# Multiplying a table of ones into an unused bank while TensorE waits

**Profiler page.** One profiled execution on the slowest core, in us unless ns is written; L12 is line 12 of the kernel. 1 busy time (PEld: TensorE's weight loads), 2 busy tenths in 40 slices (PEclk: granted clock), 3 DMA queues, 4 the chain that ended last, 5 costly groups with the idle time before them and its releaser, 6 DMA issues. The chain is left out here.

```text
span 2393.2 us, 48146 instructions
## 1 busy us (share of the span) xinstructions
PE 2047.1 (86%) x17661; PEld 1737.5 (73%) x17662; DVE 1053.8 (44%) x2434; ACT 790.3 (33%) x1414; POOL 715.3 (30%) x1020
## 2 busy tenths in 40 slices
PE   6999985997696988999985999983999986699993
PEld 4777773996475986767763899972776865599993
DVE  4654545222554334645556222216564546522223
ACT  1341432443112321440431444434252241133334
POOL 3242323342101003232432344432243141334442
PEclk9999995999796998999985999995999996699997
DMA  4222207112004002212325211112323125111114
GB/s 125 47 46 46 47 20 219 32 39 63 19 0 150 18 3 41 36 32 46 55 61 176 89 39 39 38 43 70 50 49 54 22 46 172 55 40 39 39 39 135
DMA packets 64312, 142.38 MB, mean 59 GB/s; under 512 B 23957, under 2 KB 48393, under 8 KB 62888
## 3 DMA queue, kind: packets, MB, share of 16 engines
q0 software_dynamic: 36448, 75.22, 13.9%
q1 hardware_dynamic: 27720, 65.17, 9.0%
HBM read 83.92 MB, written 25.07 MB: 46 GB/s over the span
## 5 line engine op out<-in xcount | busy, mean ns | idle before, releaser
L1303 PE MATMUL pH_f<-xT_f,own_f 96*128 96x128 f32 (+3 forms) x3840 | 489.1, 284 | 2.2 <-DVE xT_f L1380 2.2
L1303 PEld LDWEIGHTS pH_f<-xT_f,own_f 96*128 96x128 f32 (+1 forms) x3840 | 472.9, 194 | 3.8 <-DVE xT_f L1380 3.8
L521 DVE TENSOR_REDUCE nm_a<-banks_a 98x2 f32<-98x392 f32 x576 | 298.7, 560 | 171.2 <-PE banks_a L670 171.0
L1313 PE MATMUL pY_f<-w,hT_f 128*128 (+1 forms) x2112 | 370.5, 326 | 3.3 <-DVE y_f L1392 2.3
L1313 PEld LDWEIGHTS pY_f<-w,hT_f 128*128 128x128 f32 (+1 forms) x2112 | 340.4, 186 | 4.5 <-issue 4.5
L466 ACT ACTIVATE pr_a<-banks_a 98x784 f32<-98x784 f32 x288 | 235.5, 819 | 278.9 <-PE banks_a L713 178.0
L1352 ACT ACTIVATE hT_f<-pH_f 128x384 f32<-128x384 f32 (+1 forms) x336 | 165.3, 492 | 477.1 <-PE pH_f L1303 477.1
L1269 POOL DMA_INDIRECT expert_rows_out<-y_f,dst x144 | 142.2, 987 | 432.0 <-DVE y_f L1392 423.2
L670 PE MATMUL banks_a<-ka_a,qa_a 48*98 48x196 f32 x2304 | 253.0, 337 | 13.3 <-DVE nm_a L521 12.2
L697 PE MATMUL banks_a<-qa_a,ka_a 49*98 49x196 f32 x2304 | 228.5, 333 | 5.2 <-ACT pr_a L466 3.9
L670 PEld LDWEIGHTS banks_a<-ka_a,qa_a 48*98 48x98 f32 x2304 | 178.1, 161 | 66.1 <-DVE nm_a L521 50.3
(11 more groups left out here) (213 smaller groups left out, 2306.3 us busy)
## 6 DMA issues: line engine op xcount, KB each, us to landing
w<-in_L_w_dram SPq DMA_DIRECT2D x6, 4608.0 KB
qa_a<-bias_a POOLq DMA_DIRECT2D x144, 98.0 KB
got_f<-expert_rows_out SPq DMA_DIRECT2D x40, 294.0 KB
qa_a<-qk_a POOLq DMA_DIRECT2D x72, 98.0 KB
ka_a<-qk_a POOLq DMA_DIRECT2D x72, 98.0 KB
expert_rows_in<-xn POOLq DMA_DIRECT2D x12, 588.0 KB, 29.4
inv_a<-inverses POOLq DMA_DIRECT2D x132, 52.1 KB, 2.1
rel<-in_L_rel_dram SPq DMA_DIRECT2D x3, 1792.0 KB
```

Of the source, the lines that this page charges most:

```text
L521: dve.tensor_reduce(nm[:, g % 2, hh, j], banks[0:T, score_bank(u, hh), 0:DUO].rearrange("p (t k) -> p t k", t=2), AX.X, ALU.max, negate=Tr ...
L1303: ins = pe.matmul(pH[:, k % 2, g, j * rows:(j + 1) * rows], own[0:kk, k % 2, kt, f:f + P], xT[0:kk, k % 2, kt], start=kt == 0, stop=kt == 1)
L1313: ins = pe.matmul(pY[:, t * C:(t + 1) * C], hT[:, k % 2, j, t * r:(t + 1) * r], w2[:, bass.ds(e * (KF * C) + j * C, C)], start=j == 0, sto ...
```

**Timings so far.**

| what | before |
|---|---|
| time, median of 3 executions | 2395.89 us (2394.19 to 2408.5) |
| profiled execution: its own time, span | 2395.0 us, 2393.2 us |
| mean granted TensorE clock | 0.909 |
| TensorE busy (matmul) | 2047.1 us, 86% |
| VectorE, ScalarE, GpSimd busy | 44%, 33%, 30% |
| TensorE waiting for VectorE's normed tile, attention (L642) | 61.3 us in 3 waits |
| TensorE waiting for GpSimd's one-hot tables, routing's map (L897) | 44.6 us in 22 waits |
| TensorE waiting for VectorE's normed tile, Fourier (L1492) | 34.5 us in 1 wait |
| TensorE waiting for gathered rows, experts (L1292) | 31.1 us in 29 waits |
| TensorE waiting for VectorE's normed tile, routing (L857) | 23.1 us in 3 waits |

**Computes.**

```python
def layer(x, l):                       # x: 16 x 14 x 14 x 192
    h = norm(x)
    x = x + (fourier_mixer(h) if l == 1 else attention(h))
    h = norm(x)
    gate, picked = top_k(softmax(h @ Wg), picks[l])
    for n in range(picks[l]):
        hidden = func[l](h @ W1[picked[n]] + b1[picked[n]])
        x = x + gate[n] * (hidden @ W2[picked[n]] + b2[picked[n]])
    return x
```

**Modification.** TensorE gets multiplications of the table of ones by itself (128 x 128 by 128 columns) into a bank that nothing reads at that time: 20 at the head of an attention stage (not the first layer's), 18 at the head of a routing by token, 2 after each group of its map, 10 after the map's last transpose, 22 at the head of an expert stage once the weights are there, 35 in the middle of the collecting (not the last layer's), 18 at the head of the Fourier stage. Nothing else changes.

```diff
@@ -253,6 +253,12 @@
     for at in range(0, NT, NT // RSTD_PARTS):
         part = slice(at, at + NT // RSTD_PARTS)
         pool.tensor_tensor(chip.rstd[:, part], var[:, part], chip.mhalf[:, part], ALU.pow).then_inc(s_rstd, 1)
+
+
+def keep_busy(chip, pe, bank, times):
+
+    for _ in range(times):
+        pe.matmul(bank[:, 0:P], chip.ones[:], chip.ones[:], start=True, stop=True)
 
 
 def attention(chip, layer):
@@ -750,6 +756,8 @@
                             if t == 1 and p == pairs[-1]:
                                 ins.then_inc(done, 1)
 
+            if layer:
+                keep_busy(chip, pe, banks[:, BANK_SIDE + 1], 20)
             for c in range(NCH):
                 if c:
                     pe.wait_ge(s_max, 2 * c * STEPS)
@@ -874,6 +882,7 @@
                     pe.wait_ge(s_out, k - 1)
                 pe.transpose(banks[0:T, BACK + k % 2, 0:P], lrow[:, k % 2], chip.ident[:]).then_inc(s_logit, 1)
 
+            keep_busy(chip, pe, banks[:, BACK + 1], 18)
             pe.wait_ge(ex.gate_in, ex.gate_ready)
             turn(0)
             turn(1)
@@ -897,8 +906,10 @@
                     ins = pe.matmul(banks[q:q + WIDE, MAP, 0:P], oh_tile[:, g % 2, j], oh_row[:, g % 2, j],
                                     start=g == 0 and j < PARTS, stop=g == GROUPS - 1 and j >= PICKS_G - PARTS)
                 ins.then_inc(s_map, 1)
+                keep_busy(chip, pe, banks[:, ROWS], 2)
             pe.wait_ge(s_by_tile, 1)
             pe.transpose(banks[:, MAP_TURNED, 0:P], by_tile[:], chip.ident[:]).then_inc(s_map, 1)
+            keep_busy(chip, pe, banks[:, ROWS], 10)
 
         @block.sync
         def _(sp):
@@ -1316,6 +1327,7 @@
 
             pe.wait_ge(s_one, 1)
             pe.wait_ge(ex.weights_in, ex.weights_ready)
+            keep_busy(chip, pe, pH[:, 0, 0], 22)
             turn_rows(0, 0, 1)
             pe.wait_ge(s_xT, 1)
             hidden(0, 0)
@@ -1339,6 +1351,9 @@
                     tile(i, k, lambda i: None)
                 else:
                     result(i, k)
+            if todo and out is None:
+                pe.wait_ge(s_summed, len(todo) // 2)
+                keep_busy(chip, pe, pH[:, 0, 0], 35)
 
         @block.scalar
         def _(act):
@@ -1522,6 +1537,8 @@
                             ins = pe.matmul(inv[:, i, t * C:(t + 1) * C], weights.idft[:, r, t], z[:, i, :, r], start=r == 0, stop=r == 1)
                 ins.then_inc(s_i, 1)
 
+            for _ in range(18):
+                pe.matmul(fwd[:, 0, 0:P], chip.ones[:, 0:KC], chip.ones[:], start=True, stop=True)
             pe.wait_ge(s_neg, 6)
             pe.wait_ge(weights.weights_in, weights.weights_ready)
 
```

**Predicted.** Where the change acts, TensorE was taken to run at its lower clock (granted 0.50) after idling. Savings of 12 + 3 + 2.5 + 3 - 1 = 19.5 us led from 2395.9 to 2376 us, range 2358 to 2394.

**Outcome.** The kernel now needs 0.83% more time.

The changed kernel takes 2415.48 us (median of 20 executions, 2404.81 to 2443.84) against 2397.38 us before (20 executions, 2388.47 to 2426.32): a ratio of 1.0083, with a 95% interval of 1.0057 to 1.011. It is slower by about 0.8%.

A forecast was written before the change was run, and what follows sets the result against it.

The forecast's parts named there:

- Routing's head: Turning and scoring in routing at the full clock: 6 us saved in each of third and fourth layers, 3 in first.
- The expert heads: At the heads of the expert stages, a warm clock saves 3 us; over the four layers 3 us net.
- The Fourier head: At the start of the Fourier stage, 4.60 us of TensorE work at 0.50; 2.5 us counted as saved.
- The attention heads: At the attention heads, no gain: TensorE waits another 5.96 us for VectorE's copy and the clock can fall again.
- the collecting: The 35 fillers in the collecting may end late, a loss of 1 us.
- The other side: If the clock stays low, 22 fillers outlast four waits by 4 us each, routing's 18 three by 2.5: about 2419 us.

**Why the prediction was wrong.**

**The main cause: the map, which the sum left out.** The prediction summed gains at the heads of the stages to 19.5 us and forecast 2376 us. It gave no price to the two fillers (multiplications of the table of ones) after each group of routing's map, and that is the step that failed. Before, a group of the map (1.05 us of TensorE) came every 1.68 us, as fast as VectorE and GpSimd made its tables, so there seemed to be room. But the clock there is at its lower level, where two fillers take another 1.16 us: together 2.21 us, more than 1.68. TensorE became the limit of a stage that VectorE and GpSimd had paced, and the maps grew from 9.99, 26.65 and 26.66 us to 13.79, 35.17 and 35.17, by 20.8 us. The kernel before with only these fillers added was slower by 1.1% (interval 0.7% to 1.5%), with 21.0 us more outside attention; the changed kernel without them came back to a ratio of 1.002 (0.9986 to 1.0054), its maps to 9.99, 26.65 and 26.65 us. A loss was to be seen in the profile before: 0.46 us for a 96-row multiplication of 128 columns at the lower clock, two of them a group, against a wait of 1.26 us for each pair of groups, some 12 us in the 20 pairs (an estimate, 20 x (4 x 0.46 - 1.26)). Among the groups a filler took 0.58 us, and the loss was 20.8.

**The clock in the map.** Nor was the cost paid once until the clock was up. With two fillers a group it stayed at 0.50 for all of the 35 us in which TensorE was busy 34.83; with four, in one execution, it rose after about 4 us, and the groups came every 1.68 us again.

**Routing's head: right in its mechanism, too large in its sum.** The prediction counted 3, 6 and 6 us for turning and scoring at the full clock. The stretch up to the map became 5.6, 2.5 and 1.0 us shorter, 9.1 us in all. Where the work ran through at the full clock, the size was right: in the variant with four fillers in the map, whose turning and scoring of the third layer ran unbroken, that stretch took 33.49 us (from 1247.83 to 1281.32), 6.8 us less than before. In the changed kernel a new wait broke in, which the kernel before does not have there (timeline of TensorE, third and fourth layer; L865 turns, L875 scores):

```profile
1290.75 0.84 PE L865 MATMUL banks_r<-ident,xn 98*96 98x98 f32 x8
1294.32 0.88 PE L875 MATMUL banks_r<-xT_r,wg 96*32 96x98 f32 x16 [2.73 <-issue]
...
2048.39 0.54 PE L875 MATMUL banks_r<-xT_r,wg 96*32 96x98 f32 x15
2052.94 0.32 PE L875 MATMUL banks_r<-xT_r,wg 96*32 96x98 f32 x1 [4.02 <-issue]
```

TensorE stood still for 2.73 and 4.02 us, in the fourth layer in the midst of a scoring step, for nothing that the profile shows as a releaser, and the multiplications behind the gap run at the lower clock again (a scoring step takes 0.88 us instead of 0.54). What held it was not tested; that it waited for its own instructions, while the expert weights filled the DMA engines, is a guess. The DMA records fit it: the changed kernel and its variants have six such standstills of 2.09 to 4.64 us, and in each a 16 KB packet of the instruction queue ended 1.3 to 1.7 us before TensorE went on. The kernel before has such packets in its routing too, without a standstill, and whose instructions they carry isn't shown.

**The expert heads: no gain where 3 us net were forecast.** From the map's transpose to the end of the stage the three layers changed by -1.7, -0.2 and +0.8 us, and the second layer's stage grew by 2.5 us, +1.4 us in all. The arithmetic of the forecast was right as far as it went, with hidden layers of 2.94 us instead of 5.49; but it priced the 22 fillers behind the weights and gave nothing for the 10 behind the map. Those are TensorE's last work ahead of the barrier that ends routing, and GpSimd issues the first gather of rows behind it (third layer, before and after):

```profile
1312.85 1.11 POOL L1262 DMA_INDIRECT x_f<-expert_rows_in,src  x1 [3.93 <-POOLq L822]
1354.60 1.11 POOL L1273 DMA_INDIRECT x_f<-expert_rows_in,src  x1 [7.85 <-POOLq L830]
```

The gather began 4.26 us after the map's transpose (at 1350.34) instead of 2.36 us (at 1310.49); then the 22 ran, 5.18 us after the 3.05 us of the ten. The first rows were turned 10.30, 10.05 and 9.11 us after the transpose in the three layers instead of 5.49, 7.84 and 5.21 us, which costs about as much as the clock gives. In the second layer the 22 fillers took 7.14 us, and the first transposes came 27.64 us after the stage's first step instead of 22.55 us, 5.1 us later, for a hidden layer of 4.27 us instead of 6.45.

**The Fourier head: forecast 2.5 us, measured 0.2.** Its fillers ended 3.47 us before the first normed tiles came, the clock fell again, and the first transform took 5.95 us instead of 6.26.

**The attention heads and the collecting: as forecast, or better.** Nothing was forecast for the attention heads, because TensorE waits a second time, for VectorE's copy; that wait is still there (6.55 us instead of 5.96), with 3.97 us of transposes behind it as before (3.98), and these start 15.06 us after the stage's first step instead of 15.07. The collecting was given 1 us of loss; from the third layer's last result to the next stage's first step it took 35.76 us instead of 36.11. The attention head's wait in the changed kernel, fourth layer:

```profile
1697.39 3.97 PE L648 MATMUL banks_a<-ident,xn_a 98*96 98x98 f32 x20 [6.55 <-DVE xT_a L370]
```

**The other side** was given as about 2419 us, near to the measured 2415.48, but by another way: fillers that outlast the waits at the heads. The nearness is luck. One of its terms doesn't follow from its own prices either: 18 fillers of 0.46 us are 8.3 us, which outlasts routing's waits (23.1 us in 3, 7.7 us each) by 0.6 us and not by 2.5. The time did stay within 1% of before, as forecast with a chance of 0.55, but on the slower side; the chance of 0.05 for slower by over 1% stands beside an interval of 0.57% to 1.1%; the range of 2358 to 2394 us was too low by 21 us.

**What stays open.** The stages outside attention explain 13.0 us, 0.54%, a little less than the interval's lower end of 0.57%. The rest may lie in the falls of the clock within attention, which lengthen single executions (35 us in the profiled one). They occur in a kernel with no filler at any head and in the first layer's attention, which no filler precedes, so the fillers at the heads aren't needed for them. The kernel before has long executions at a lower clock as well (2442.37 us at a mean of 0.894, 2393.91 us at 0.910). Whether the change makes them more frequent was not settled. Of the changed kernel's executions 9 of 20 took over 15 us more than the quickest; with all fillers but none in the map it was 5 of 12, with one in the map 6 of 10. The kernel before had 6 of 20 and 8 of 29, and with the map's two fillers alone it was 3 of 10. That points at the other fillers, but the numbers are too small to show it.

**What to carry to other kernels.**

Price a filler at the clock that holds where it stands, and against the pace of the stage: work and filler together must fit the time between two releases at the lower clock, or an engine with time to spare becomes the one that all wait for (here 1.05 + 1.16 us against 1.68). A head filler paid here where real work followed it at once, in routing (9.1 us in three stages); behind a gap of 3.47 us, at the Fourier head, the clock had fallen again. Fillers ahead of a barrier hold up every engine: ten of them put off the third layer's first gather by 1.9 us. And read the granted clock of the stretch itself; a full busy share alone doesn't tell that it rose.

**What the runs showed of the hardware that I had not expected.**

- With two fillers after each group of the map the granted clock stayed at 0.50 while TensorE was busy 34.83 of 35.00 us; with four, in one execution, it rose to 1.00 after about 4 us.
- In the midst of attention, after a wait of 2.19 us, the clock went to 0.50 and stayed there with TensorE busy 12.00 of 12.00 us; that stage took 384.84 us instead of 349.79.
- At the full clock, TensorE stopped for 2.73 and 4.02 us in routing with no releaser that the profile shows, which it did not do in the kernel before, at the lower clock.
